# Recurrent layer: a running bias multiplied as two fp32r parts behind the state tiles, instead of as one fp32 product ahead of them

## The chip, the cores and the metric

The kernel runs on one core of a Trainium2 chip. The metric is the device time of one execution in microseconds (us). TensorE (PE in the rows), VectorE (DVE), ScalarE (ACT) and GpSimd (POOL) each run their own list of instructions in order and meet at semaphores.

## The reference, cut to what matters

The reference is a block of four layers over 16 sequences of 256 tokens with 128 channels: attention (A), a feed-forward layer with routed experts (B), a recurrent layer (C), and the feed-forward layer again (D). The change is in C, which carries a matrix `W` and a bias `bb` for each head from one chunk of 64 tokens to the next:

```python
def step(carry, inp):
    W, bb = carry
    xq_c, xk_c, xv_c = inp
    ...
    Z1 = xk_c @ W + bb
    mu = Z1.mean(-1, keepdims=True)
    std = jnp.sqrt(Z1.var(-1, keepdims=True) + EPS)
    x_hat = (Z1 - mu) / std
    ...
    dW = jnp.einsum('bhkc,bhkd->bhcd', eta * xk_c, grad_x)
    db = (eta * grad_x).sum(-2, keepdims=True)
    Wn, bn = (W - dW, bb - db)
    Zq = xq_c @ Wn + bn
    ...
    return ((Wn, bn), out)
_, outs = jax.lax.scan(step, (W0, b0), (cq, ck, cv))
```

## The kernel before, in words

The sequences are taken in 8 pairs. A pair goes through the four layers, and the next pair follows; nearly all of it is the same program eight times. In layer C a pair has 4 chunks, and each chunk is done in two halves of 8 heads, which gives `STEPS = 8` steps `n`. Columns `half(n)` of a 1024-wide tile belong to step `n`, so steps `n` and `n + 2` use the same half and the same heads.

The state `W` stays in PSUM banks 4 and 5. `update(n)` on TensorE adds the gradient `eg` to it, ScalarE copies the result into the SBUF tile `Wst` in two instructions (`states_copy`, L1089, semaphore `w_copied`), and `states` (L863 to L874) multiplies keys or queries with it, in eight small products. The bias is not kept as a sum: GpSimd adds the gradients of all tokens of a half into `Est` (L1631, semaphore `e_sum`), and TensorE multiplies `Est` with the constant `sum64`, which adds up the 64 tokens of each sequence and lays the sum under all of them (L867, before the eight products). This bias product is fp32. There are two kinds of `states`: `keys_states(n + 1)` writes the `Z1` of the next step (semaphore `z_ps`), and `query_states(n - 1)` the `Zq` of the last one (`q2_ps`). A pair has six of the first kind (the first two steps use `first_states`) and eight of the second.

Round `n` of TensorE's loop (L942) is, from the third on: `update(n - 1)`, `transposed(n - 3)`, `keys(n)`, `keys_states(n + 1)`, `output(n - 3)` (the output projection), `query_states(n - 1)`, `target(n + 1)`. Rounds 1 and 2 have projections of keys and queries (`keysT`, `queriesT`) in place of some of these, and the last round, `n = 8`, is `update(7)`, `transposed(6)`, `query_states(7)`, after which transposes of the next layer's normalised input follow.

On ScalarE a squaring of `Z1` follows `z_ps` and one of `Zq` follows `q2_ps` (L1095); on VectorE the row sums of the squares (L1487, in step `n` for `Zq` of `n - 2` and then for `Z1` of `n + 1`) give the variances. A step on VectorE runs from the scaling of `Z1` (L1514) over the gradient to `eg` (L1538), which needs `gc` from GpSimd (L1621 after VectorE's L1525, and L1625). GpSimd's order in a step is: two small factors `ra` (L1618, L1619), the two passes over `gc`, the residual of an earlier step, and the sum `Est`.

The code writes the order of each engine by hand; there is no scheduler. The type `fp32r` is TensorE's reduced form of fp32, and `by_parts` (L578) already multiplies projections as three fp32r products of a rounded part and a remainder.

Of the kernel before, what the change touches and what calls it, by code (L numbers as in the profile page):

```python
# [8 lines left out]
P = 128  # L9
PAIRS = BATCHES // 2  # L10
CHUNK = 64
# [21 lines left out]
fp32 = mybir.dt.float32  # L33
# [54 lines left out]
def hybrid_block(nc, t, out, layers="ABCD"):  # L88

    def sb(name, shape, dt=fp32):  # L90
        return nc.alloc_sbuf_tensor(name, shape, dt).ap()
# [98 lines left out]
    Wst = sb("Wst", [P, 2, HP, P])  # L190
    Est = sb("Est", [P, N])
    outT = sb("outT", [P, HP, P])
# [83 lines left out]
    def half(n):  # L276
        return slice(n % 2 * HALF, (n % 2 + 1) * HALF)
# [12 lines left out]
    with nc.Block() as block:  # L290
# [15 lines left out]
        def _(act):  # L306
# [11 lines left out]
            act.wait_ge(ld_small, 16 * (len(small) - SMALL_POOL))  # L318
            act.wait_ge(ld_small_pool, 16 * SMALL_POOL)

        @block.gpsimd
# [188 lines left out]
    def at(name, count):  # L510

        return count + turn[0] * PER_PAIR[name]
# [9 lines left out]
    with nc.Block() as block:  # L522
# [15 lines left out]
        def _(pe):  # L538
# [285 lines left out]
            def ttt():  # L824
# [37 lines left out]

                def states(bank, xT, n, full, updates):  # L863

                    o = PS[:, bank, :]
                    pe.wait_ge(S["e_sum"], at("e_sum", updates))
                    pe.matmul(o, sum64, Est[:, half(n)], start=True, stop=False, skip_group_check=True)  # L867
                    pe.wait_ge(S["w_copied"], at("w_copied", 2 * updates))
                    for h in range(4):
                        for b in range(2):  # L870
                            a, hp = n // 2 * P + b * CHUNK, n % 2 * 4 + h
                            last = pe.matmul(o[b * CHUNK:(b + 1) * CHUNK, h * P:(h + 1) * P], xT[:, hp, a:a + CHUNK],  # L872
                                             Wst[:, b, hp, :], start=False, stop=True, skip_group_check=True)
                    last.then_inc(full, 1)  # L874
# [4 lines left out]

                def keys_states(n):  # L880
                    states(n % 2, xkT, n, S["z_ps"], n - 1)

# [59 lines left out]
                for n in range(1, STEPS + 1):  # L942
# [14 lines left out]
                    elif n < LAST:  # L957
                        transposed(n - 3)
                        keys(n)
                        keys_states(n + 1)  # L960
                        output(n - 3, slot("y", n - 3)).then_inc(S["ring_full"], 1)
                        query_states(n - 1)
# [600 lines left out]
        def _(pool):  # L1563
            steps = [0]

            def link(ins):
                steps[0] += 1
                ins.then_inc(S["pool_step"], 1)
                pool.wait_ge(S["pool_step"], steps[0])
# [26 lines left out]
            def ttt(l):  # L1596
                def col(ap, n):

                    return ap[:, n % 2 * 8:n % 2 * 8 + 8]
# [4 lines left out]
                def residual(n):  # L1604
# [3 lines left out]
                    pool.tensor_tensor(x[:, c, :], x[:, c, :], yo, ALU.add).then_inc(S["res"], 1)  # L1608

                pool.wait_ge(S["xn_ready"], at("xn_ready", CHUNKS * (l + 1)))  # L1610
                pool.tensor_tensor(x, x, beo_rep.unsqueeze(1).to_broadcast([P, CHUNKS, CH]), ALU.add).then_inc(S["res"], 1)  # L1611
                pool.wait_ge(S["eta_ready"], at("eta_ready", 1))
                pool.wait_ge(S["w_init"], at("w_init", 1))
                for n in range(STEPS):
# [3 lines left out]
                    pool.tensor_tensor(col(ra, n), col(rs, n), eta[:, own], ALU.mult)  # L1618
                    link(pool.tensor_tensor(col(ra64, n), col(rs, n), eta64[:, own], ALU.mult))  # L1619
                    pool.wait_ge(S["s1_ready"], at("s1_ready", n + 1))  # L1620
                    pool.tensor_tensor(heads(gc), heads(gxh), bc(s1, n), ALU.subtract)  # L1621
# [6 lines left out]
                    pool.wait_ge(S["eg_ready"], at("eg_ready", n + 1))  # L1628
                    if n >= 2:
                        pool.wait_ge(S["q2_ps"], at("q2_ps", n - 1))  # L1630
                    pool.tensor_tensor(Est[:, hf], Est[:, hf], eg[:, hf], ALU.add).then_inc(S["e_sum"], 1)  # L1631
                residual(LAST - 2)
# [44 lines left out]
```

## Time and profile before

| what | value |
|---|---|
| time, median of 3 runs | 1541.5 us (1539.33 to 1543.96) |
| the profiled execution's own time | 1537.48 us |
| its span, first to last instruction | 1535.7 us |
| busy: TensorE, VectorE, ScalarE, GpSimd | 1403.9, 1103.4, 685.7, 399.4 us |
| mean granted TensorE clock | 0.974 |

Busy time is summed over the whole span, in which stages with different limits follow one another. A TensorE product counts from its start to its modelled end, and products overlap, so the distance from one start to the next tells more than a duration.

### The profile page before, as it was taken

To read this page: it belongs to the slowest core of one execution; us is meant where nothing else is said; L and a number is where in the kernel's file an instruction comes from. 1 tells how busy PE (TensorE), PEld (TensorE's weight loads), DVE (VectorE), ACT (ScalarE), POOL (GpSimd) and SP (SyncE) were. 2 spreads that over 40 slices of the span, in tenths; PEclk is the share of its full clock that TensorE was granted. 3 is DMA by queue.
4 is the path that set the end of the run, shared out by engine and by line. 5 is a ranking of instruction groups with operands and counts; after the bars stand their busy time and mean duration, and the time that the engine had idled before them with its cause. 6 is when DMAs were issued, how large, how long until landed. Compare 5 with 4: busy or idle time off the path is not lost.

```text
span 1535.7 us, 27317 instructions
## 1 busy us (share of the span) xinstructions
PE 1403.9 (91%) x10557; PEld 970.7 (63%) x10597; DVE 1103.4 (72%) x3090; ACT 685.7 (45%) x1279; POOL 399.4 (26%) x586
## 2 busy tenths in 40 slices
PE   3499989999899998999999998999989999999998
PEld 2266666666666666666666666666666666666665
DVE  2767876769666796668776787676976679666785
ACT  3134544345433554336543454434543355433652
POOL 2031431124220350204402143112512035020440
PEclk9799999999999999999999999999999999999999
DMA  7000000000000000000000000000000000000000
GB/s 209 8 1 1 2 8 8 1 1 1 8 8 1 1 1 8 8 1 1 2 15 1 1 2 8 8 1 1 2 8 8 1 1 2 8 8 1 2 1 7
DMA packets 21424, 13.96 MB, mean 9 GB/s; under 512 B 8080, under 2 KB 20160, under 8 KB 21296
## 3 DMA queue, kind: packets, MB, share of 16 engines
q1 hardware_dynamic: 17136, 7.30, 1.9%
q10 hardware_dynamic: 3664, 3.55, 0.8%
q8 instruction: 84, 1.38, 0.4%
q0 software_dynamic: 496, 1.37, 0.3%
q14 instruction: 44, 0.36, 0.1%
HBM read 10.11 MB, written 2.10 MB: 8 GB/s over the span
## 4 chain that ended last, share of the span: by engine, by line
PE 78%; DVE 12%; ACT 3%; issue 1%; DMA 0%; SPq 0%
PE PS L793 10%; PE PS L580 9%; PE PS L872 7%; PE PS L582 7%; PE PS L581 7%; PE PS L867 6%; PE PS L923 4%; PE PS L542 3%; PE PS L902 3%; PE PS L912 2%; PE PS L784 2%; PE PS L851 2%; PE PS L607 2%; PE PS L859 1%; PE PS L662 1%
## 5 line engine op out<-in xcount | busy, mean ns | idle before, releaser
L793 PE MATMUL PS<-wdT,region 128*128 128x128 f32 x1152 | 163.7, 286 | 12.0 <-DVE region L1458 9.0
L793 PEld LDWEIGHTS PS<-wdT,region 128*128 128x128 f32 x1152 | 138.7, 191 | 48.6 <-DVE region L1458 20.6
L872 PEld LDWEIGHTS PS<-Wst,region 128*64 128x64 f32 x1792 | 95.5, 136 | 84.9 <-issue 42.5
L1059 ACT ACTIVATE region<-PS 128x512 f32<-128x512 f32 x144 | 86.1, 598 | 140.0 <-PE PS L582 139.8
L1458 DVE TENSOR_TENSOR region<-region,PS 128x512 f32<-128x512 f32 x128 | 87.9, 687 | 63.2 <-PE PS L784 63.2
L872 PE MATMUL PS<-Wst,region 128*64 128x128 f32 x1792 | 122.6, 279 | 0.0
L1095 ACT ACTIVATE region<-PS 128x512 f32<-128x512 f32 x128 | 76.4, 597 | 100.6 <-PE PS L872 100.4
L1450 DVE TENSOR_TENSOR region<-region,PS 128x512 f32<-128x512 f32 x144 | 97.9, 680 | 28.2 <-ACT region L1059 27.0
L1621 POOL TENSOR_TENSOR region<-region,s 128x512 f32<-128x512 f32 x64 | 66.7, 1043 | 197.2 <-DVE s L1525 197.2
L1487 DVE TENSOR_REDUCE var<-region 128x8 f32<-128x512 f32 x128 | 86.9, 679 | 42.1 <-ACT region L1095 42.1
L867 PE MATMUL PS<-Est,sum 128*128 128x512 f32 x224 | 115.0, 595 | 0.0
L1089 ACT ACTIVATE Wst<-PS 64x512 f32<-64x512 f32 x128 | 75.7, 591 | 45.6 <-PE PS L902 42.9
L1631 POOL TENSOR_TENSOR Est<-Est,region 128x512 f32<-128x512 f32 x64 | 81.9, 1280 | 40.2 <-DVE region L1538 40.2
L542 PE MATMUL PS<-band,identb 128*128 128x512 bf16 x272 | 79.8, 422 | 9.9 <-PEq L455 7.0
L1079 ACT ACTIVATE region<-PS 128x512 f32<-128x512 f32 x128 | 75.5, 596 | 26.1 <-PE PS L582 19.9
L1575 POOL TENSOR_TENSOR region<-region,bq_rep 128x88 f32<-128x88 f32 x32 | 12.1, 378 | 287.0 <-ACT region L1020 287.0
L923 PE MATMUL PS<-wo,outT 128*128 128x128 f32 x512 | 74.9, 292 | 11.7 <-ACT outT L1079 11.7
L923 PEld LDWEIGHTS PS<-wo,outT 128*128 128x128 f32 x512 | 66.0, 202 | 18.7 <-ACT outT L1079 15.9
L1611 POOL TENSOR_TENSOR x<-x,beo_rep 128x512 f32<-128x512 f32 x8 | 10.1, 1268 | 250.8 <-DVE xn L1219 250.8
L580 PE MATMUL PS<-xnT,wgT 128*128 128x512 f32 x144 | 66.1, 459 | 2.6
L1625 POOL TENSOR_TENSOR region<-region,ra 128x512 f32<-128x512 f32 x64 | 66.7, 1042 | 5.0
L1637 POOL TENSOR_TENSOR region<-x,xn 128x512 f32<-128x512 f32 x16 | 20.3, 1268 | 170.4 <-DVE xn L1219 170.4
(313 smaller groups left out, 3373.0 us busy)
## 6 DMA issues: line engine op xcount, KB each, us to landing
x<-L_attn_a_x SPq DMA_DIRECT2D x16, 128.0 KB, 2.8
out<-region SPq DMA_DIRECT2D x16, 128.0 KB, 2.5
region<-L_attn_b_wq ACTq DMA_DIRECT2D x1, 512.0 KB, 5.0
region<-L_ffn_Wg SPq DMA_DIRECT2D x1, 512.0 KB, 5.9
region<-L_ffn_Wu SPq DMA_DIRECT2D x1, 512.0 KB, 15.1
region<-L_attn_b_wk ACTq DMA_DIRECT2D x1, 512.0 KB, 7.8
region<-L_ffn_Wd SPq DMA_DIRECT2D x1, 512.0 KB, 21.6
region<-L_attn_b_wv ACTq DMA_DIRECT2D x1, 512.0 KB, 10.9
```

What stands on the lines that cost most here:

```text
L542: pe.matmul(PS[:, bank, :], identb, band[:, 0:512], start=True, stop=True)
L580: pe.matmul(o, lhs[:, 0], rhs[:, 0], start=start, stop=False)
L581: pe.matmul(o, lhs[:, 1], rhs[:, 0], start=False, stop=False)
L582: return pe.matmul(o, lhs[:, 0], rhs[:, 1], start=False, stop=True)
L793: last = pe.matmul(PS[:, 0, c * P:(c + 1) * P], hid[k][:, c * P:(c + 1) * P], wdT[:, order[k], :], start=(k == 0 and c == 0), stop=(k == B ...
L867: pe.matmul(o, sum64, Est[:, half(n)], start=True, stop=False, skip_group_check=True)
L872: last = pe.matmul(o[b * CHUNK:(b + 1) * CHUNK, h * P:(h + 1) * P], xT[:, hp, a:a + CHUNK], Wst[:, b, hp, :], start=False, stop=True, skip ...
L923: last = pe.matmul(o[:, 0:CH], outT[:, h, :], wo[:, h, :], start=(h == k and not first and n != LAST), stop=(h == k + 3 and n != LAST - 1))
L1059: act.activation(sg[k % 3], PS[:, 2 + k % 2, :], ACT.Silu).then_inc(S["sg_ready"], 1)
L1450: dve.tensor_tensor(hid[k], sg[k % 3], PS[:, 4 + k % 2, :], ALU.mult).then_inc(S["t_done"], 1)
L1458: dve.tensor_tensor(hid[k], hid[k], PS[:, 6 + k % 2, :], ALU.mult).then_inc(S["hid_ready"], 1)
L1487: dve.reduce_sum(col(dst, n), heads(src), AX.X).then_inc(S[ready], 1)
```

## The change

The bias is prepared by GpSimd in two parts: `Eparts[:, 0]` is `Est` rounded to fp32r, `Eparts[:, 1]` what the rounding left. TensorE multiplies both with an fp32r copy of `sum64`, and does it after the eight products with the state instead of before them; in `keys_states` of rounds 3 to 6 the output projection is put between the two (`between`). The two `query_states` of the last steps (`updates >= LAST`) keep the fp32 product with `Est` itself, but also after the eight products. On GpSimd the parts of step `n - 1` are made in step `n`, behind `ra` and `ra64`, and only their end raises `e_sum`; the sum `Est` now waits for its own completion before GpSimd goes on.

```diff
-    Est = sb("Est", [P, N])
+    Est, Eparts = sb("Est", [P, N]), sb("Eparts", [P, 2, N], fp32r)
+    sum64r = sb("sum64r", [P, P], fp32r)
...
+            act.activation(sum64r, sum64, ACT.Copy)
...
-                def states(bank, xT, n, full, updates):
+                def states(bank, xT, n, full, updates, between=None):
 
                     o = PS[:, bank, :]
-                    pe.wait_ge(S["e_sum"], at("e_sum", updates))
-                    pe.matmul(o, sum64, Est[:, half(n)], start=True, stop=False, skip_group_check=True)
                     pe.wait_ge(S["w_copied"], at("w_copied", 2 * updates))
                     for h in range(4):
                         for b in range(2):
                             a, hp = n // 2 * P + b * CHUNK, n % 2 * 4 + h
-                            last = pe.matmul(o[b * CHUNK:(b + 1) * CHUNK, h * P:(h + 1) * P], xT[:, hp, a:a + CHUNK],
-                                             Wst[:, b, hp, :], start=False, stop=True, skip_group_check=True)
+                            pe.matmul(o[b * CHUNK:(b + 1) * CHUNK, h * P:(h + 1) * P], xT[:, hp, a:a + CHUNK],
+                                      Wst[:, b, hp, :], start=h == 0, stop=False, skip_group_check=True)
+                    if between:
+                        between()
+                    pe.wait_ge(S["e_sum"], at("e_sum", updates))
+                    if updates >= LAST:
+                        last = pe.matmul(o, sum64, Est[:, half(n)], start=False, stop=True, skip_group_check=True)
+                    else:
+                        pe.matmul(o, sum64r, Eparts[:, 0, half(n)], start=False, stop=False, skip_group_check=True)
+                        last = pe.matmul(o, sum64r, Eparts[:, 1, half(n)], start=False, stop=True, skip_group_check=True)
                     last.then_inc(full, 1)
...
-                        keys_states(n + 1)
-                        output(n - 3, slot("y", n - 3)).then_inc(S["ring_full"], 1)
+                        keys_states(n + 1, lambda: output(n - 3, slot("y", n - 3)).then_inc(S["ring_full"], 1))
...
+                def parts(n):
+
+                    if n >= LAST - 1:
+                        return
+                    if n >= 2:
+                        pool.wait_ge(S["q2_ps"], at("q2_ps", n - 1))
+                    link(pool.tensor_copy(Eparts[:, 0, half(n)], Est[:, half(n)]))
+                    pool.tensor_tensor(Eparts[:, 1, half(n)], Est[:, half(n)], Eparts[:, 0, half(n)].bitcast(fp32),
+                                       ALU.subtract).then_inc(S["e_sum"], 1)
...
                     link(pool.tensor_tensor(col(ra64, n), col(rs, n), eta64[:, own], ALU.mult))
+                    if n:
+                        parts(n - 1)
...
-                    if n >= 2:
-                        pool.wait_ge(S["q2_ps"], at("q2_ps", n - 1))
-                    pool.tensor_tensor(Est[:, hf], Est[:, hf], eg[:, hf], ALU.add).then_inc(S["e_sum"], 1)
+                    total = pool.tensor_tensor(Est[:, hf], Est[:, hf], eg[:, hf], ALU.add)
+                    if n >= LAST - 1:
+                        total.then_inc(S["e_sum"], 1)
+                    else:
+                        link(total)
```

TensorE, round 3, from the end of `keys(3)` to the start of `target(4)`, before (`PS<-Wst` are the products with the state, `PS<-Est,sum` the bias, `wqo` and `wo` the output projection):

```order
L851 MATMUL PS<-ident,region 128x128 x3
L867 MATMUL PS<-Est,sum 128x512 [waits e_sum]
L872 MATMUL PS<-Wst,region 64x128 [waits w_copied]
L872 MATMUL PS<-Wst,region 64x128 x7
L920 MATMUL PS<-wqo,xnT 128x128 [waits ring_free]
L923 MATMUL PS<-wo,outT 128x128 [waits ring_free]
L923 MATMUL PS<-wo,outT 128x128 x3
L867 MATMUL PS<-Est,sum 128x512 [waits e_sum,xh2_ready]
L872 MATMUL PS<-Wst,region 64x128 [waits w_copied]
L872 MATMUL PS<-Wst,region 64x128 x7
L859 MATMUL PS<-gbe,onesb 128x512 [waits grad_ready]
```

The same place of the change (lines are those of the changed file):

```order
L853 MATMUL PS<-ident,region 128x128 x3
L872 MATMUL PS<-Wst,region 64x128 [waits w_copied]
L872 MATMUL PS<-Wst,region 64x128 x7
L928 MATMUL PS<-wqo,xnT 128x128 [waits ring_free]
L931 MATMUL PS<-wo,outT 128x128 [waits ring_free]
L931 MATMUL PS<-wo,outT 128x128 x3
L880 MATMUL PS<-Eparts,sum64r 128x512 [waits e_sum]
L881 MATMUL PS<-Eparts,sum64r 128x512
L872 MATMUL PS<-Wst,region 64x128 [waits w_copied,xh2_ready]
L872 MATMUL PS<-Wst,region 64x128 x7
L880 MATMUL PS<-Eparts,sum64r 128x512 [waits e_sum]
L881 MATMUL PS<-Eparts,sum64r 128x512
```

The wait for `w_copied` now stands directly behind `keys(3)`, and the instruction that completes `Z1` stands behind the output projection.

TensorE, the last round of a pair, from the end of `transposed(6)` to the first transpose of the next layer, before:

```order
L912 MATMUL PS<-ident,region 128x128 x3
L867 MATMUL PS<-Est,sum 128x512 [waits e_sum,xh2_ready]
L872 MATMUL PS<-Wst,region 64x128 [waits w_copied]
L872 MATMUL PS<-Wst,region 64x128 x7
L565 MATMUL PS<-ident,xn 128x128 [waits xn_ready]
```

The same place of the change:

```order
L920 MATMUL PS<-ident,region 128x128 x3
L872 MATMUL PS<-Wst,region 64x128 [waits w_copied,xh2_ready]
L872 MATMUL PS<-Wst,region 64x128 x7
L878 MATMUL PS<-Est,sum 128x512 [waits e_sum]
L567 MATMUL PS<-ident,xn 128x128 [waits xn_ready]
```

Here the product is still the fp32 one, and it has moved from ahead of the wait for `w_copied` to the end.

GpSimd, from the sum of step 1 to the first pass over `gc` in step 2, before:

```order
L1631 TENSOR_TENSOR Est<-Est,region 128x512 [waits eg_ready]
L1618 TENSOR_TENSOR ra<-rs,eta 128x8 [waits rs_ready]
L1619 TENSOR_TENSOR ra<-rs,eta 128x8
L1621 TENSOR_TENSOR region<-region,s 128x512 [waits s1_ready,pool_step]
```

The same place of the change:

```order
L1648 TENSOR_TENSOR Est<-Est,region 128x512 [waits eg_ready]
L1635 TENSOR_TENSOR ra<-rs,eta 128x8 [waits rs_ready,pool_step]
L1636 TENSOR_TENSOR ra<-rs,eta 128x8
L1623 CAST Eparts<-Est 128x512 [waits pool_step]
L1624 TENSOR_TENSOR Eparts<-Est,Eparts 128x512 [waits pool_step]
L1640 TENSOR_TENSOR region<-region,s 128x512 [waits s1_ready]
```

A cast and a subtraction of 128x512 stand in the queue between the small factors and `gc`.

## Rows read from the trace of the kernel before

**Rows 1.** Page, parts 1 and 5: engine, busy us; line, count, busy, mean ns.

```profile
PE 1403.9 (91%) x10557; PEld 970.7 (63%) x10597; DVE 1103.4 (72%) x3090; ACT 685.7 (45%) x1279; POOL 399.4 (26%) x586
...
L867 PE MATMUL PS<-Est,sum 128*128 128x512 f32 x224 | 115.0, 595 | 0.0
```

**Rows 2.** Stage view, rounds 3 to 6: length, busy us by engine, PEclk.

```profile
172.10:203.40 31.30, 31.30 (x358) 21.07 (x356) 28.80 (x56) 17.97 (x37) 16.49 (x26) 1.00 0.01 2
```

**Rows 3.** Timeline of TensorE, round 1: start, us, engine, line, operation.

```profile
154.58 1.02 PE L867 MATMUL PS<-Est,sum 128*128 128x512 f32 x2
155.53 1.09 PE L872 MATMUL PS<-Wst,region 128*64 128x128 f32 x16
156.56 0.51 PE L580 MATMUL PS<-xnT,wk 128*128 128x512 f32 x1
156.90 0.39 PE L581 MATMUL PS<-xnT,wk 128*128 128x512 f32 x1
...
157.37 0.40 PE L580 MATMUL PS<-xnT,wk 128*128 128x512 f32 x1
```

**Rows 4.** Timeline of TensorE, rounds 2 and 3.

```profile
162.66 0.69 PE L902 MATMUL PS<-region,xk 64*64 64x64 f32 x32
...
172.09 0.69 PE L902 MATMUL PS<-region,xk 64*64 64x64 f32 x32
...
175.63 0.49 PE L920 MATMUL PS<-wqo,xnT 128*128 128x128 f32 x2
...
176.84 1.02 PE L867 MATMUL PS<-Est,sum 128*128 128x512 f32 x2
```

**Rows 5.** Timeline of GpSimd, steps 1, 3 and 4.

```profile
153.64 0.20 POOL L1619 TENSOR_TENSOR ra<-rs,eta 128x8 f32<-128x8 f32 x1
...
179.22 1.28 POOL L1631 TENSOR_TENSOR Est<-Est,region 128x512 f32<-128x512 f32 x1 [0.46 <-DVE region L1538]
...
180.62 0.20 POOL L1619 TENSOR_TENSOR ra<-rs,eta 128x8 f32<-128x8 f32 x1
183.43 1.04 POOL L1621 TENSOR_TENSOR region<-region,s 128x512 f32<-128x512 f32 x1 [2.61 <-DVE s L1525]
```

**Rows 6.** Source view of line 1640: duration ns min/median/max.

```profile
L1640 POOL COPY Est<-b_start x8: 1036/1037/1045, 107.7 to 1385.3; 128x1024 f32<-128x1024 f32 x8
```

**Rows 7.** Timeline of ScalarE, rounds 2 and 3.

```profile
163.42 1.21 ACT L1089 ACTIVATE Wst<-PS 64x512 f32<-64x512 f32 x2
...
175.74 0.60 ACT L1095 ACTIVATE region<-PS 128x512 f32<-128x512 f32 x1 [0.25 <-PE PS L872]
```

**Rows 8.** Timeline of VectorE, steps 3 and 4.

```profile
176.86 0.68 DVE L1487 TENSOR_REDUCE var<-region 128x8 f32<-128x512 f32 x1
...
178.45 0.69 DVE L1538 TENSOR_TENSOR region<-PS,region 128x512 f32<-128x512 f32 x1 [0.30 <-POOL region L1625]
...
184.63 0.68 DVE L1487 TENSOR_REDUCE var<-region 128x8 f32<-128x512 f32 x1
...
186.21 0.69 DVE L1538 TENSOR_TENSOR region<-PS,region 128x512 f32<-128x512 f32 x1 [0.30 <-POOL region L1625]
```

**Rows 9.** Timeline, all engines, round 8 and what follows.

```profile
210.61 0.69 PE L902 MATMUL PS<-region,xk 64*64 64x64 f32 x32
...
211.37 1.21 ACT L1089 ACTIVATE Wst<-PS 64x512 f32<-64x512 f32 x2 [0.32 <-PE PS L902]
...
211.73 1.07 PE L867 MATMUL PS<-Est,sum 128*128 128x512 f32 x2
...
212.74 1.09 PE L872 MATMUL PS<-Wst,region 128*64 128x128 f32 x16
...
213.88 0.60 ACT L1095 ACTIVATE region<-PS 128x512 f32<-128x512 f32 x1 [0.49 <-PE PS L872]
214.51 0.69 DVE L1487 TENSOR_REDUCE var<-region 128x8 f32<-128x512 f32 x1 [1.47 <-ACT region L1095]
...
220.10 0.29 DVE L1548 TENSOR_TENSOR x<-x,PS 128x128 f32<-128x128 f32 x1 [3.09 <-PE PS L923]
```

More of the change, by code:

```diff
@@ L878, in first_states, with keys_states @@
                     by_parts(PS[:, n, :], xnT2[:, :, 0:P], wz[:, :, half(n)], start=False).then_inc(S["z_ps"], 1)
-                def keys_states(n):
-                    states(n % 2, xkT, n, S["z_ps"], n - 1)
+                def keys_states(n, between=None):
+                    states(n % 2, xkT, n, S["z_ps"], n - 1, between)
                 def query_states(n):
```

## The prediction

> **What bounds the kernel now.** The page comes first. TensorE is busy 91% of the span, and the bias product has 224 records of a modelled 595 ns, two for each of 112 products (14 `states` a pair, 8 pairs) [rows 1]. Read alone, this says that a cheaper product pays in full. So the stage has to be looked at next. In rounds 3 to 6 of the first pair TensorE has no visible gap at the full clock (PEclk 1.00), but VectorE too is busy 28.80 of 31.30 us [rows 2]. The timelines then tell which of the two sets the pace. VectorE's step, from one L1538 to the next, lasts 7.76 us (178.45 to 186.21), and its only stop is 0.30 us at L1538, for GpSimd's `gc` [rows 8]; four such steps of 7.77 us lead from 178.45 to the last `eg` at 209.52. VectorE never waits for TensorE there; TensorE follows a little behind it. A shorter TensorE round therefore gains nothing in these steps, and only what VectorE or the tail of the pair waits for counts: the moment when `Z1` is complete (then ScalarE's square and VectorE's L1487) and, in the last round, when `Zq` is.
>
> **The prices.** The old bias product takes 0.95 us from its start to that of the state products, these take 1.03 us, and fp32r products of 512 columns 0.34 us (the first behind fp32) and some 0.235 us (the following: 156.56 to 156.90, and 157.37 for three) [rows 3]. A pair of fp32r products is then 0.34 + 0.235 = 0.57 us, 0.38 us less than before, and between 0.47 us (both follow fp32r) and 0.67 us (0.1 us more before a following mode change) at the bounds. 96 of the 112 products change so, 16 stay fp32 and only move.
>
> On GpSimd a 128x512 subtraction has its like in the sum, 1.28 us; a hop from one instruction to one that waits for it is about 0.1 us (L1538 ends at 179.14, the sum starts at 179.22) [rows 5, 8]. The cast to fp32r has no row. The nearest is the copy of 128x1024 in 1037 ns [rows 6]; half of that is 0.52 us, and with a fixed part as long as the 0.20 us of a 128x8 operation [rows 5] it is 0.62 us. I take 0.62, since a cast has one input like the copy; the bounds are 0.52 and 1.28 us (a two-input pass). The Trainium skill, GPSIMD Engine Reference, § 3.1 "Elementwise — side-by-side cycle accounting", states 769 ns measured for 512 elements in a tight one-input loop at about 1.8 cycles an element; by that estimate the cast would be 0.15 us dearer and the sum below 10.4 us instead of 9.2, and no row here shows a cast on GpSimd.
>
> **Round 1.** The parts of step 0 queue on GpSimd behind the small factors of step 1, which ended at 153.84 [rows 5]. With a hop for the sum's new wait, one ahead of the cast, 0.62, a hop, 1.28 and a hop, `e_sum` comes at 153.84 + 0.2 + 0.62 + 0.1 + 1.28 + 0.1 = 156.14. TensorE, which now starts the state products at 154.58 and ends them at 155.61, waits until then and is done at 156.71, where it was at 156.56 [rows 3]: +0.15 us, with `keysT` and the next `Z1`'s square queued behind the wait. `query_states(0)` later in the round has everything in time and gives back 0.38. `update(1)` comes at 162.66 - 0.23 = 162.43 [rows 4].
>
> **Round 2.** Before, the bias product covered the wait for `Wst`, whose copies end at 164.63, 1.97 us after `update` begins [rows 4, 7]. Now TensorE stands still until 162.43 + 1.97 + 0.1 = 164.50, works 1.03 us and only then does the pair: `Z1` at 166.10, against 165.75 before (1.12 us after the copies). +0.35; `query_states(1)` gives back 0.38; `update(2)` starts at 172.09 - 0.03 = 172.06 [rows 4].
>
> **Round 3 and the steady steps.** Here three things stand ahead of the completed `Z1`: the wait for `Wst` (172.06 + 1.97 + 0.1), the state products (1.03) and now also the output projection, 1.21 us from 175.63 to 176.84 [rows 4], then the pair: 176.94. Before, it was complete at 175.63. ScalarE's square follows after 0.11 us and lasts 0.60 [rows 7], so VectorE's L1487 can start at 177.68 instead of 176.86 [rows 8]. Of these 0.82 us the 0.30 us for which L1538 waited anyway are cover; the rest delays L1538 by 0.52 us. If that cover were gone, each step would pay it.
>
> In the following steps `update` can start 0.77 us after L1538 (0.69 and a hop) since TensorE's round has become shorter than VectorE's step. Counted from L1538, the square is done at 0.77 + 1.97 + 0.1 + 1.03 + 1.21 + 0.57 + 0.71 = 6.36 us, where L1487 stood at 184.63 - 178.45 = 6.18 [rows 8]. 0.2 us late is within the 0.30: no further loss, and no gain. GpSimd's parts end, again counted from L1538, at 2.37 + 0.2 + 0.62 + 0.1 + 1.28 = 4.57 us (the small factors end at 180.82), and `gc` started at 4.98 us after an idle time of 2.61 [rows 5, 8]: hidden, with 0.4 us to spare. So the last `eg` is some 0.5 us late.
>
> **The last round.** TensorE was the later one here: `update(7)` started at 210.61 [rows 9], when `eg` (209.52 + 0.69 and a hop) could have been used at 210.3. With the `eg` 0.5 us late it starts at 210.8: +0.2. Then comes the largest term. Before, the fp32 bias product ran from 211.73 to 212.74, just while ScalarE copied `Wst` (211.37 to 212.58), and the state products followed at once [rows 9]. Now the state products wait for the same copies, and the whole 0.95 us of fp32 product follows them. It stays fp32, so it saves nothing, and behind it are only waiters: ScalarE's square (213.88), VectorE's L1487, which had been idle 1.47 us for it, the normalisation queued behind that, the transposes, and the end of the layer at 220.10 [rows 9]. All of it moves by 0.2 + 0.95 = 1.15 us.
>
> **The sum.** 1.15 us for each of 8 pairs is +9.2 us; the fp32r copy of `sum64` in the prologue is one ScalarE instruction in a wait. On the profiled execution's own 1537.5 us (span 1535.7 and 1.8 around it) that gives 1546.7. The median of the runs was 1541.5, 4.0 above that execution, and I forecast against it: 1550.7 us.
>
> The bounds: if `eg` is not late, and `update(7)` comes at 210.3, the pair loses 0.95 - 0.3 = 0.65, in all +5. If the cast takes 1.28 us, `e_sum` in round 1 is 0.66 later, which reaches `eg` of step 3 in full, and in steps 4 to 6 the parts end at 5.23 us, 0.25 past the moment at which `gc` started, so that these three steps lose 0.25 each: `eg` is 0.52 + 0.66 + 0.75 = 1.93 late, `update(7)` 1.6, and the pair loses 2.55, in all +20. The likeliest case alone: 1546 to 1556.
>
> **Rivals.**
> *TensorE is the bound.* For it: 31.30 busy of 31.30 us [rows 2], and the chain of waits that leads through its products. Then 96 times 0.38 us, less 8 times 0.95 for the last round, is 36.5 - 7.6 = 29 us faster: 1512.5. Against it: VectorE's 0.30 us of idle time per step are all that could be recovered there, and they are owed to GpSimd [rows 8]. The Trainium skill, FP8 and Floating Point Precision, section "TensorE Precision Notes", has true fp32 as four passes through the array; the rows agree (0.95 against 0.235), and by that rule two single passes would win wherever TensorE sets the pace.
>
> *No change.* The savings of the first two rounds reach `eg`: 4 times 0.38 without the waits that I count against them is 1.5 us earlier, which would turn the 0.52 late into 1.0 early; `update(7)` could then come at most 0.3 to 0.7 earlier, and 0.95 - 0.7 leaves +2 us in all, 1543.5. It decides if the parts are ready before 155.6 and the state copies come earlier than I follow them. For it: these rounds are where VectorE does wait for TensorE. Against: three prices with hops would all have to be too high.
>
> *GpSimd becomes the bound.* A cast as dear as a two-input pass pushes `gc`: +20 us, 1562, as worked out above. It decides from a cast of about 1.0 us, when the 0.4 us to spare are used up. For it: the cast is shown nowhere. Against: the copy's rate.
>
> **How the numbers follow.** My forecast 0.55, the dear cast 0.12, no change 0.18, TensorE as the bound 0.15. A change of 0.3% (4.6 us) is about what can be told from none. So slower 0.67, same 0.18, faster 0.15. The range leaves out the faster case below and little above: 1536 to 1562.
>
> **What would show it.** In the profile after: bias products in fp32r about 0.57 us a pair; a stop of some 0.5 us on TensorE ahead of the state products in every round; L1487 of step 3 waiting some 0.8 us for ScalarE, and VectorE's steps after it still 7.77 us; GpSimd's cast at about 0.6 us; in round 8 an fp32 product behind the state products, and the layer 1.15 us longer. I am wrong if the steps after round 3 become shorter than 7.7 us, if `gc` starts behind the subtraction, or if round 8's product finds cover.

## The result, and the profile after

The kernel after takes 1549.78 us (median of 4 runs, 1548.99 to 1550.79), the kernel before 1541.95 us beside it (4 runs, 1539.33 to 1543.96): ratio 1.006, 95% interval [1.0038, 1.0081]. The change makes the kernel slower by more than the 0.3% that can be told from none. The profiled execution took 1549.35 us, with a span of 1547.6 us.

In the kernel after, L872 are the products with the state, L878 the fp32 bias product, L880 and L881 the fp32r pair, L910 `update`, L928 and L931 the output projection, L1096 the copies to `Wst`, L1102 the squares, L1494 the sums of squares, L1545 `eg`, L1640 the first pass over `gc`. Its page, parts 1 and 4 (busy us by engine; shares of the chain that ended last):

```profile
PE 1386.8 (90%) x10557; PEld 974.5 (63%) x10597; DVE 1106.0 (71%) x3090; ACT 683.7 (44%) x1280; POOL 492.3 (32%) x682
...
PE 61%; DVE 21%; ACT 7%; issue 3%; POOL 3%; DMA 0%; SPq 0%; DVEq 0%; POOLq 0%
```

TensorE is 17.1 us less busy than in [rows 1], GpSimd 92.9 us more, and the time is longer all the same: the busy sums say nothing of the end. The groups by line (count, busy us, mean ns, idle us before and its releaser) give the prices:

```profile
L872 PE MATMUL PS<-Wst,region 128*64 128x128 f32 x1792 | 122.6, 279 | 26.3 <-ACT Wst L1096 23.5
...
L1494 DVE TENSOR_REDUCE var<-region 128x8 f32<-128x512 f32 x128 | 87.2, 681 | 51.1 <-ACT region L1102 51.1
...
L1624 POOL TENSOR_TENSOR Eparts<-Est,Eparts 128x512 fp32r<-128x512 f32 x48 | 61.3, 1277 | 3.8
L880 PE MATMUL PS<-Eparts,sum64r 128*128 128x512 f32 x96 | 47.2, 491 | 2.5 <-POOL Eparts L1624 2.5
...
L1623 POOL CAST Eparts<-Est 128x512 fp32r<-128x512 f32 x48 | 29.4, 612 | 3.1
...
L878 PE MATMUL PS<-Est,sum 128*128 128x512 f32 x32 | 18.0, 645 | 0.0
```

The cast takes 612 ns. The parts hold TensorE up for only 2.5 us in all; ahead of the state products it now stands still for 26.3 us, where before it had no idle time, and nearly all of that is for the copies to `Wst`. The wait of VectorE's sums for ScalarE's squares, that is, for a completed `Z1` or `Zq`, grew to 51.1 us. In the kernel before it was 42.1:

```profile
L1487 DVE TENSOR_REDUCE var<-region 128x8 f32<-128x512 f32 x128 | 86.9, 679 | 42.1 <-ACT region L1095 42.1
```

The stage view of rounds 3 to 6 (length, busy us by engine, granted clock), moved by 1 us for a reason told below, answers to [rows 2]:

```profile
173.10:204.40 31.30, 29.72 (x369) 21.37 (x371) 28.82 (x56) 17.56 (x37) 24.03 (x37) 1.00 0.01 2
```

TensorE now has 1.6 us without work there, and VectorE is as busy as it was (28.82 against 28.80): the products became cheaper where VectorE sets the pace.

**Where the time went.** The rows of the two kernels can only be laid side by side once their origins are. The first GpSimd instruction of layer C starts at 139.62 us before and at 140.69 after, and the stretch 70 to 72 us of the prologue shows why, first before, then after:

```profile
70.00:72.00 2.00, 1.96 (x9) 1.15 (x7) 0.77 (x2) 0.44 (x1) 0.00 (x0) 1.00 0.00 0
```

```profile
70.00:72.00 2.00, 2.00 (x6) 1.19 (x5) 0.00 (x0) 0.60 (x1) 0.00 (x0) 0.50 0.00 0
```

The granted clock (the number after the five engines) is still at its lower level there. This is not the change's: in the kernel before with a filler at the end of layer C (below), which is the same program up to there, layer C starts at 141.24, and in the changed kernel with a second cast (below) at 139.70. So 1.07 us is taken off every time of the first pair after. Layer C, from the start of that instruction to the start of the last addition to `x`, lasts 80.48 us before and 81.75 to 81.77 after in the pairs that no fall of the clock disturbs: **+1.27 us, 10.2 us in eight pairs.**

TensorE in rounds 1 to 3 after, for [rows 3, 4]:

```profile
155.74 1.09 PE L872 MATMUL PS<-Wst,region 128*64 128x128 f32 x16
157.12 0.50 PE L880 MATMUL PS<-Eparts,sum64r 128*128 128x512 f32 x1 [0.29 <-POOL Eparts L1624]
157.46 0.40 PE L881 MATMUL PS<-Eparts,sum64r 128*128 128x512 f32 x1
157.69 0.39 PE L582 MATMUL PS<-xnT,wk 128*128 128x512 f32 x1
...
163.49 0.69 PE L910 MATMUL PS<-region,xk 64*64 64x64 f32 x32
...
165.51 1.09 PE L872 MATMUL PS<-Wst,region 128*64 128x128 f32 x16 [0.74 <-ACT Wst L1096]
...
173.15 0.69 PE L910 MATMUL PS<-region,xk 64*64 64x64 f32 x32
...
175.17 1.09 PE L872 MATMUL PS<-Wst,region 128*64 128x128 f32 x16 [0.31 <-ACT Wst L1096]
176.19 0.49 PE L928 MATMUL PS<-wqo,xnT 128*128 128x128 f32 x2
176.52 1.06 PE L931 MATMUL PS<-wo,outT 128*128 128x128 f32 x8
177.33 0.48 PE L880 MATMUL PS<-Eparts,sum64r 128*128 128x512 f32 x1
177.65 0.40 PE L881 MATMUL PS<-Eparts,sum64r 128*128 128x512 f32 x1
177.98 1.09 PE L872 MATMUL PS<-Wst,region 128*64 128x128 f32 x16
```

The stops at 165.51 and 175.17 are for `Wst`, where before the fp32 product stood in the wait, and in round 3 the pair is the last of four things. VectorE (for [rows 8]):

```profile
178.71 0.69 DVE L1494 TENSOR_REDUCE var<-region 128x8 f32<-128x512 f32 x1 [0.73 <-ACT region L1102]
...
180.04 0.69 DVE L1545 TENSOR_TENSOR region<-PS,region 128x512 f32<-128x512 f32 x1
...
187.81 0.69 DVE L1545 TENSOR_TENSOR region<-PS,region 128x512 f32<-128x512 f32 x1 [0.26 <-POOL region L1644]
...
195.59 0.69 DVE L1545 TENSOR_TENSOR region<-PS,region 128x512 f32<-128x512 f32 x1
```

It stops 0.73 us for the square, `eg` of step 3 is at 178.97 on the clock of before (178.45 there: 0.52 late), and its steps stay 7.77 us. GpSimd in step 4 (for [rows 5]):

```profile
182.59 0.61 POOL L1623 CAST Eparts<-Est 128x512 fp32r<-128x512 f32 x1
183.28 1.28 POOL L1624 TENSOR_TENSOR Eparts<-Est,Eparts 128x512 fp32r<-128x512 f32 x1
184.96 1.04 POOL L1640 TENSOR_TENSOR region<-region,s 128x512 f32<-128x512 f32 x1 [0.41 <-DVE s L1532]
```

The parts end 0.41 us before `gc` can start: hidden. Round 8 and what follows, all engines (for [rows 9]):

```profile
211.93 0.69 PE L910 MATMUL PS<-region,xk 64*64 64x64 f32 x32
...
212.68 1.21 ACT L1096 ACTIVATE Wst<-PS 64x512 f32<-64x512 f32 x2 [0.46 <-PE PS L910]
...
214.04 1.09 PE L872 MATMUL PS<-Wst,region 128*64 128x128 f32 x16 [0.66 <-ACT Wst L1096]
...
215.06 1.13 PE L878 MATMUL PS<-Est,sum 128*128 128x512 f32 x2
216.22 0.60 ACT L1102 ACTIVATE region<-PS 128x512 f32<-128x512 f32 x1 [1.23 <-PE PS L878]
216.85 0.69 DVE L1494 TENSOR_REDUCE var<-region 128x8 f32<-128x512 f32 x1 [2.19 <-ACT region L1102]
...
218.06 0.33 PE L567 MATMUL PS<-ident,xn 128*128 128x128 f32 x1 [1.87 <-DVE xn L1226]
...
222.44 0.29 DVE L1555 TENSOR_TENSOR x<-x,PS 128x128 f32<-128x128 f32 x1 [3.09 <-PE PS L931]
```

From the start of the state products to the square it is 2.18 us; before it was 213.88 - 212.74 = 1.14. So the fp32 product behind them costs 1.04 us. `update(7)` starts at 210.86 on the clock of before, 0.25 late, and the state products 0.23 late; 1.04 and 0.23 are the 1.27.

**The rest of the difference.** The spans of the two profiled executions lie 11.9 us apart: 1.07 in the prologue, 9.8 in the eight layers C, 1.0 in all the rest. The 9.8 are less than eight times 1.27 because some layers C of either kernel are 1.2 to 2.1 us longer: 4 of 8 before, by 6.1 us together, 3 of 8 after, by 5.6. In each of these the clock falls just behind TensorE's stop of 1.87 to 1.89 us ahead of the transposes, which every pair of both kernels has. In the fourth pair after:

```profile
766.00:768.00 2.00, 0.13 (x2) 0.09 (x2) 1.26 (x4) 0.90 (x2) 0.00 (x0) 1.00 0.00 0
768.00:770.00 2.00, 2.00 (x15) 1.89 (x16) 1.17 (x4) 0.00 (x0) 0.00 (x0) 0.82 0.00 0
770.00:772.00 2.00, 1.36 (x7) 0.96 (x5) 0.00 (x0) 0.60 (x1) 0.00 (x0) 0.50 0.00 0
...
774.00:776.00 2.00, 1.78 (x5) 0.67 (x5) 1.27 (x5) 0.96 (x2) 0.02 (x1) 0.50 0.00 0
```

TensorE does nothing until 767.9, and then its last products of the layer run at 0.50, that is at 1.2 instead of 2.4 GHz. The third pair has the same stop and stays at 1.00. A second fall recurs outside layer C: in every kernel of this document the clock falls in the attention between two layers C, for a shorter or a longer time. From the last addition of one layer C to the start of the next it is 100.5 to 100.9 us with the shorter fall and 101.6 to 102.4 with the longer; before and after have four longer ones of seven each. Neither fall has a part in the working of the change, but they move every comparison by some microseconds, as the experiments show.

### The profile page after: what moved, and what is told of

Its sections match the earlier page's. It is cut to its first block, busy times and chain, and to the rows that moved or that the text cites. A ratio compares the mean times of both kernels' runs of the same rounds, so it can differ in the third digit from the quotient of the medians.

```text
span 1547.6 us, 27397 instructions
## 1 busy us (share of the span) xinstructions
PE 1386.8 (90%) x10557; PEld 974.5 (63%) x10597; DVE 1106.0 (71%) x3090; ACT 683.7 (44%) x1280; POOL 492.3 (32%) x682
## 4 chain that ended last, share of the span: by engine, by line
PE 61%; DVE 21%; ACT 7%; issue 3%; POOL 3%; DMA 0%; SPq 0%; DVEq 0%; POOLq 0%
PE PS L795 10%; PE PS L582 6%; PE PS L872 5%; PE PS L584 5%; PE PS L583 5%; PE PS L931 3%; PE PS L544 3%; ACT Wst L1096 3%; PE PS L786 2%; PE PS L910 2%; PE PS L880 2%; PE PS L609 2%; DVE var L1494 1%; ACT region L1102 1%; PE PS L664 1%
## 5 line engine op out<-in xcount | busy, mean ns | idle before, releaser
L872 PE MATMUL PS<-Wst,region 128*64 128x128 f32 x1792 | 122.6, 279 | 26.3 <-ACT Wst L1096 23.5
L872 PEld LDWEIGHTS PS<-Wst,region 128*64 128x64 f32 x1792 | 95.7, 136 | 61.2 <-ACT Wst L1096 32.5
L1102 ACT ACTIVATE region<-PS 128x512 f32<-128x512 f32 x128 | 76.5, 597 | 120.2 <-PE PS L881 103.2
L1494 DVE TENSOR_REDUCE var<-region 128x8 f32<-128x512 f32 x128 | 87.2, 681 | 51.1 <-ACT region L1102 51.1
L1582 POOL TENSOR_TENSOR region<-region,bq_rep 128x88 f32<-128x88 f32 x32 | 12.1, 379 | 288.5 <-ACT region L1027 288.5
L1096 ACT ACTIVATE Wst<-PS 64x512 f32<-64x512 f32 x128 | 75.9, 593 | 47.3 <-PE PS L910 44.3
L1640 POOL TENSOR_TENSOR region<-region,s 128x512 f32<-128x512 f32 x64 | 66.9, 1045 | 86.2 <-DVE s L1532 85.3
L931 PE MATMUL PS<-wo,outT 128*128 128x128 f32 x512 | 74.6, 292 | 11.7 <-ACT outT L1086 11.7
L931 PEld LDWEIGHTS PS<-wo,outT 128*128 128x128 f32 x512 | 65.9, 201 | 19.0 <-ACT outT L1086 19.0
L1016 ACT ACTIVATE std<-mv,eps_ln 128x4 f32<-128x4 f32 (+1 forms) x24 | 7.1, 297 | 129.1 <-DVE mv L1218 129.1
```

The lines of the kernel that those rows point to most:

```text
L931: last = pe.matmul(o[:, 0:CH], outT[:, h, :], wo[:, h, :], start=(h == k and not first and n != LAST), stop=(h == k + 3 and n != LAST - 1))
L1096: act.activation(Wst[rows, :, k:k + 4, a * AD:(a + 1) * AD], PS[rows, 4:6, k * AD:(k + 4) * AD].rearrange("p b (h d) -> p b h d", d=AD), A ...
L1102: act.activation(dst, PS[:, bank, :], ACT.Square).then_inc(S[done], 1)
L1494: dve.reduce_sum(col(dst, n), heads(src), AX.X).then_inc(S[ready], 1)
```

## The experiments

**Theory.** Where TensorE waits for `Wst`, a product ahead of the wait costs nothing if its own operand is ready, and one behind it costs its whole length wherever `Z1` or `Zq` is waited for. So the change loses by its order (the last fp32 product, the pair of round 2, the output projection between), not by GpSimd's work. **Rivals.** The parts on GpSimd are exposed; or TensorE's total work decides. Times below are medians with their ratio to the kernel before run beside them; "layer C" is that of an undisturbed pair.

**The two halves of the change apart.** First the order alone, fp32 kept and no parts made:

```diff
-                    if updates >= LAST:
-                        last = pe.matmul(o, sum64, Est[:, half(n)], start=False, stop=True, skip_group_check=True)
-                    else:
-                        ...
+                    last = pe.matmul(o, sum64, Est[:, half(n)], start=False, stop=True, skip_group_check=True)
...
-                    if n:
-                        parts(n - 1)
```

> The move without the split: the bias is one fp32 product with Est, behind the state products and (rounds 3 to 6) the output projection; GpSimd makes no parts and raises e_sum with the sum, as before the change. Theory A: TensorE's round is then 2.02 (update to state products) + 1.03 + 1.0 + 0.95 + 1.03 + 0.95 + 1.21 = 8.2 us and longer than VectorE's 7.77, so TensorE is the bound, 0.4 us in each of 4 rounds; rounds 1 to 3 lose 4 times 0.38: 3.3 us a pair, 27 us more than the change, 1577 us, 1.022 of before (1.015 to 1.028). Theory B (the parts are the cost): faster than the change, about 1.000.

Measured: 1578.04 us, 1.0254 [1.021, 1.0297]; layer C 85.34; the steps, from one `eg` to the next, 8.3 to 8.5 us. Rounds 3 to 6 and one of VectorE's sums (L1490 here):

```profile
172.10:203.40 31.30, 30.08 (x350) 20.09 (x349) 27.08 (x52) 15.87 (x33) 14.51 (x24) 1.00 0.01 2
```

```profile
188.61 0.69 DVE L1490 TENSOR_REDUCE var<-region 128x8 f32<-128x512 f32 x1 [0.69 <-ACT region L1098]
```

VectorE does 1.7 us less work in the same length of time than before, and waits for the square in each step from 3 to 6: here TensorE's round, with its waits, is the longer one. The order alone costs 39 us by the ratio (36 from 1541.95).

Then the split alone, products ahead of the state products and the output projection behind. In this diff and those below, `bias(first)` waits for `e_sum` and issues the bias product or the pair; `first` says that it opens the accumulation:

```diff
+                    ahead = True
...
+                    if ahead:
+                        bias(True)
                     pe.wait_ge(S["w_copied"], at("w_copied", 2 * updates))
...
-                        keys_states(n + 1, lambda: output(n - 3, slot("y", n - 3)).then_inc(S["ring_full"], 1))
+                        keys_states(n + 1)
+                        output(n - 3, slot("y", n - 3)).then_inc(S["ring_full"], 1)
```

> The split without the move: GpSimd makes the parts as in the change, TensorE multiplies them as the fp32r pair, but ahead of the state products, where the fp32 product stood, and the output projection stands behind keys_states again. Theory A: in rounds 3 to 6 TensorE stops for e_sum, which comes 4.6 us after L1545 where it was wanted at some 2.3; Z1 is then complete 6.3 us after L1545, VectorE's L1494 is late by 0.77 us, 0.30 of which are cover, so the steps last some 8.2 us instead of 7.77, and round 1 waits 1 us longer; round 2 gains 0.57 and the last round 0.75, since their products run under the wait for Wst again. Layer C of an undisturbed pair: 81.75 of the change + 2.2, between 83 and 85 us; about 1.016 of before. Theory C (TensorE is the bound and the split is its gain): faster than before, since 96 products are 0.38 us shorter.

Measured: 1552.79 us, 1.0066 [1.0043, 1.0088]; layer C about 82.5; steps 8.33 us. A loss, smaller than expected: the last `eg` comes 2 us later than before, but the last round runs as before. TensorE waits for the parts in each step:

```profile
183.64 0.50 PE L874 MATMUL PS<-Eparts,sum64r 128*128 128x512 f32 x1 [0.91 <-POOL Eparts L1632]
```

So each half loses by itself. The parts come too late for a product that stands ahead, and a product behind is too long as fp32; together they lose 10.2 us.

**A second cast**, which makes GpSimd's part 0.7 us longer:

```diff
                     link(pool.tensor_copy(Eparts[:, 0, half(n)], Est[:, half(n)]))
+                    link(pool.tensor_copy(Eparts[:, 0, half(n)], Est[:, half(n)]))
```

> The change, with GpSimd's cast done twice (0.61 us and a hop, 0.69 us more in the queue ahead of gc in steps 1 to 6). Theory A: GpSimd's parts are hidden in steps 2 and 3, and nearly so in steps 4 to 6, where gc waits 0.41 us for VectorE in the change. With 0.69 us more, round 1 is late by 0.69 us in full, and steps 4 to 6 by 0.28 us each: 1.5 us a pair, 12 us more than the change, 1562 us, 1.013 of before (1.009 to 1.017), with VectorE's steps 4 to 6 at 8.05 us. Theory B (the parts are already exposed): 0.69 us in each of 6 steps and 8 pairs, 33 us more, 1.027. Theory C: no difference.

Measured: 1557.16 us, 1.0113 [1.0072, 1.0155]; layer C 83.54 in all pairs, 1.78 more than after; steps 8.15 us. The 1.78 make 14.2 us in eight pairs, while the medians lie 7.4 apart. In the profiled execution, at 1551.25 the shortest of four, no layer C fell in clock; the other three have no trace, so how the clock entered their times is not shown.

```profile
183.64 1.27 POOL L1625 TENSOR_TENSOR Eparts<-Est,Eparts 128x512 fp32r<-128x512 f32 x1
185.02 1.05 POOL L1641 TENSOR_TENSOR region<-region,s 128x512 f32<-128x512 f32 x1
```

`gc` now starts behind the subtraction without a wait. The 0.41 us of cover are real and GpSimd is at their edge: the second cast delays `eg` by 0.67 us in round 1, and then three steps by 0.38 each.

**The output projection behind the fp32r pair:**

```diff
-                        keys_states(n + 1, lambda: output(n - 3, slot("y", n - 3)).then_inc(S["ring_full"], 1))
+                        keys_states(n + 1)
+                        output(n - 3, slot("y", n - 3)).then_inc(S["ring_full"], 1)
```

> The change, with the output projection behind keys_states again instead of between its state products and its bias. Theory A: Z1 of round 3 is complete 1.2 us earlier, VectorE's L1494 there no longer waits 0.73 us, L1545 of step 3 waits for gc again and comes 0.55 us earlier than in the change, the steps after it last 7.77 us as before, and the 0.55 reaches the end, since update(7) waits for eg: 8 times 0.55 is 4.4 us, 1545.4 us, 1.0025 of before (1.001 to 1.005). Theory B: no difference, 1.006. Theory C: slower than the change, if the output projection filled a stop of TensorE there (at most 0.1 us a round, 4 rounds, 8 pairs: 3 us, 1.008).

Measured: 1542.38 us, 1.0023 [1.0003, 1.0043]. The last `eg` comes 0.58 us earlier and layer C is 81.45, only 0.30 less: `update(7)` is then held by TensorE, as it was before the change. Eight times 0.30 is 2.4 us, less than half of what lies between the kernels (7.4 by the medians, 5.7 by the ratios); only one layer C in eight fell in clock here, against three after, which is 3.7 us. So the ratio expected was met with a gain in the layer of about half the size expected, and the rest is luck with the clock.

**The last two fp32 products ahead again:**

```diff
+                    ahead = updates >= LAST
...
+                    if ahead:
+                        bias(True)
                     pe.wait_ge(S["w_copied"], at("w_copied", 2 * updates))
...
+                    if not ahead:
+                        last = bias(False)
```

> The change, with the two fp32 bias products of the last two query_states put back ahead of the state products; all else as changed. Theory A (a product that ends a wait now stands behind it): in the last round the fp32 product runs again while ScalarE copies Wst, so the layer ends 1.04 us earlier than in the change (it stood between 215.06 and 216.2 there), in round 7 nothing is gained since eg sets update(7). 8 times 1.0 is 8 us: 1541.5 us, 1.001 of the kernel before (0.999 to 1.003), with L1494 of the last round waiting some 1.2 us instead of 2.19. Theory B (GpSimd's parts, queued ahead of gc, are the cost): no difference from the change, 1.006. Theory C (TensorE is the bound): nearly none, since TensorE does the same work.

Measured: 1549.4 us, 1.0069 [1.0044, 1.0093]: the time expected was missed by 8 us. The trace shows the mechanism working nonetheless:

```profile
213.99 1.10 PE L873 MATMUL PS<-Est,sum 128*128 128x512 f32 x2
...
215.02 1.09 PE L883 MATMUL PS<-Wst,region 128*64 128x128 f32 x16
...
216.16 0.60 ACT L1109 ACTIVATE region<-PS 128x512 f32<-128x512 f32 x1 [0.51 <-PE PS L883]
```

From the state products to the square it is 1.14 us again, and layer C is 80.98 in the first two pairs, 0.77 less than after. (Not the full 1.04: the fp32 product starts behind `transposed`, at 213.99, and so ends some 0.4 us after the copies, which are done at 214.57.) But in the other six pairs layer C is 82.6: the clock falls there, and six of seven falls in the attention are longer ones.

**Both of these together:**

> The change with both repairs: the last two fp32 products ahead of the state products and the output projection behind keys_states; the 96 fp32r pairs stay behind the state products. Theory A: eg of step 7 as in the kernel before (69.9 us after the start of layer C), update(7) no longer late behind TensorE, so layer C of an undisturbed pair lasts 80.2 to 80.5 us (80.48 in the kernel before, 81.75 in the change). Time: 0.997 to 1.000 of before, if as many pairs have a fallen clock at the end of layer C as there (4 of 8 in its profile). Theory C: some 29 us faster, 0.98.

Measured: 1544.53 us, 1.0011 [0.9987, 1.0034]. Layer C is 80.45 in the two undisturbed pairs, as expected and as before the change; six of eight fell, and the time is a little worse than expected. The two corrections take off the whole 1.3 us by which the change had lengthened the layer.

**The clock held.** Eight small bf16 products into PSUM bank 4, which is free after the last copy, fill TensorE's stop ahead of the transposes (`keep_clock` is a helper that the kernel already has); first in the kernel after:

```diff
                         query_states(n - 1)
+                        keep_clock(4, 8)
```

> The change, with eight constant bf16 products of 512 columns (1.7 us) behind query_states(7), in the 1.87 us in which TensorE stands still before the transposes; they compute nothing that is used. Of the first four kernels the profile shows pairs whose layer C is 1.2 to 2.1 us longer than the others, with the granted clock at 0.50 for some us just behind that stop: 4 of 8 pairs in the kernel before, 3 in the change, 6 in e1_last_ahead. Theory A with a clock: the stop is what the fall follows, no pair shows it here, all eight layers C last 81.75 us; about 6 us less than the change, 1.002 of before (1.000 to 1.004). If the stop has nothing to do with it: no difference from the change, 1.006.

Measured: 1542.85 us, 0.9996 [0.9978, 1.0014]; layer C 81.72 to 81.74 in all eight pairs. The fourth pair, at the place shown above:

```profile
765.50:767.50 2.00, 2.00 (x10) 0.69 (x7) 0.85 (x3) 0.76 (x2) 0.00 (x0) 1.00 0.00 0
767.50:769.50 2.00, 1.85 (x15) 1.57 (x15) 1.59 (x5) 0.14 (x1) 0.00 (x0) 1.00 0.00 0
769.50:771.50 2.00, 1.31 (x12) 1.08 (x11) 0.00 (x0) 0.60 (x1) 0.00 (x0) 1.00 0.00 0
```

The falls in the attention remain (five longer of seven). Its 12 runs lie between 1540.73 and 1543.36. The 27 runs of the kernel before beside them lie between 1535.9 and 1550.6, and go with the clock: its mean over the execution is 0.975 in the shortest and 0.963 in the longest. The equal time is no rehabilitation of the change, since the filler helps the kernel before as well. The same line there:

> The kernel before, with only the eight bf16 products behind the last query_states. If the clock's fall behind the last stop is the filler's whole effect: recurrent layer 80.48 us in all eight pairs, no stretch of low clock behind it, and 6 to 9 us less than before (ratio 0.994 to 0.996), so the changed kernel with the same filler is 10 us slower than this one. If the filler disturbs TensorE in the last round, the layer gets longer by its 0.5 us a pair and the ratio is 0.998 to 1.001.

Measured: 1532.01 us, 0.9936 [0.9913, 0.9959]; layer C 80.45 to 80.48 in all eight pairs. Its 7 runs spread over 5.5 us, the 12 of the kernel before beside them over 12.1. With the clock held at the end of layer C in both, the change costs 1542.85 - 1532.01 = 10.8 us by the medians, which come from two chips, and 9.2 by the ratios, each to the kernel before on its own chip; 8 x 1.27 = 10.2 is seen in layer C. The layer is the cleanest measure of the change.

**The last product ahead, with the clock held:**

> The change, with the last two fp32 products ahead of the state products as in e1_last_ahead, and the filling products of e8_fill. Theory A with a clock: e1_last_ahead gained 0.77 us in each undisturbed pair (80.98 against 81.75) and lost it to the fallen clock in 6 pairs; with the clock held, all eight layers C last 80.98 us, 6 us less than e8_fill: 0.998 of before (0.996 to 1.000). If the place of the last product gains nothing: the same as e8_fill.

Measured: 1534.13 us, 0.9941 [0.9918, 0.9964]; layer C 80.98 to 81.04 in all pairs: 8.7 us below the kernel after with the filler, of which 8 x 0.73 = 5.8 in layer C. What the experiment with the last two products ahead left out of sight is there once the clock is held. The time is better than expected by what lies outside the layer: in the profiles 3.4 us lie between the layers C, where two of seven falls in the attention are longer ones here and five in the kernel after with the filler. Whether they are fewer for a reason is not shown.

**All corrections together:** the last products ahead, the output projection behind, the pair of round 2 ahead, the filler. The diff is against the kernel with both corrections above:

```diff
-                    ahead = updates >= LAST
+                    ahead = updates >= LAST or (xT is xkT and n == 3)
...
+                        keep_clock(4, 8)
```

> The changed kernel with the last two fp32 products ahead of their state products, the output projection behind the state products of the round, the fp32r pair of the third round's keys_states ahead of its state products, and eight small bf16 products behind the last query_states that keep TensorE's clock. If the products that stand between a wait and its release are the whole cost: recurrent layer 79.7 to 80.5 us in every pair (80.45 without the fp32r move, and that move's 0.5 to 0.7 us if it reaches the end), and a time of 1525 to 1534 us, ratio 0.987 to 0.994. If exposed parts or casts cost anything beside them, the layer stays at 81 us or over and the time at 1534 us or over.

Measured: 1525.03 us (6 runs, 1523.79 to 1528.04), 0.9899 [0.9871, 0.9927], the fastest version. Layer C is 80.00 to 80.04 in all pairs. In round 2 the pair stands in the wait for `Wst`:

```profile
164.52 0.48 PE L874 MATMUL PS<-Eparts,sum64r 128*128 128x512 f32 x1
164.84 0.40 PE L875 MATMUL PS<-Eparts,sum64r 128*128 128x512 f32 x1
165.50 1.09 PE L883 MATMUL PS<-Wst,region 128*64 128x128 f32 x16 [0.27 <-ACT Wst L1105]
```

The 0.44 us that step 3 gains so reach the end in full. Against the kernel before with the same filler this is 7.0 us; layer C explains 8 x 0.45 = 3.6 of them. The other 3.4 lie in the attention, where one of seven falls is a longer one here and four in the kernel before with the filler; two profiles do not tell whether these are fewer for a reason. So the two parts, placed well, are worth about 0.45 us a pair, while the filler is worth some 9 us.

## Why the prediction was right or wrong

Times on the clock of the kernel before (1.07 us taken off):

- **What bounds.** Right: VectorE's steps stay at 7.77 us with TensorE 1.6 us idle in four of them. The rival with TensorE as the bound falls here. It holds in the kernel with the order alone, where steps are 8.3 us, so the split does gain (28 us by the medians, 1578.04 to 1549.78, and 30 by the ratios), but only what the order had lost.
- **Prices.** The fp32r pair takes 0.57 us where fp32r follows (157.12 to 157.69), as predicted, and 0.65 where fp32 products follow (177.33 to 177.98), within the bounds. The cast takes 0.612 us, predicted 0.62. The Trainium skill, GPSIMD Engine Reference, § 3.1 "Elementwise — side-by-side cycle accounting", states 769 ns for 512 elements in a one-input loop; the measured 612 ns decide for this cast, and the sum by the page (10.4 us instead of 9.2) rests on a cost that isn't there.
- **Round 1.** `Z1` complete at 156.62, predicted 156.71; `update(1)` at 162.42, predicted 162.43. TensorE waited 0.29 us for the parts, until 156.05, so the rival without a change, which needed them before 155.6, lacked its condition.
- **Round 2.** State products at 164.44, predicted 164.50; `update(2)` at 172.08, predicted 172.06. That the pair behind the wait costs here was shown by putting it ahead: 0.44 us.
- **The stop ahead of the state products.** Forecast as some 0.5 us in every round. It is 0.74 us in round 2, 0.31 in rounds 3 to 7 and 0.66 in the last one, so in the steady rounds this was too long; nothing in the sum hung on it.
- **Round 3.** The sum at 177.64, predicted 177.68; `eg` 0.52 late, as predicted. Putting the output projection behind took 0.58 off. The 0.4 us to spare on GpSimd is 0.41, and the second cast showed what lies beyond it. VectorE's cover of 0.30 us was nearly used up in the steady steps, as the 0.2 late in the prediction said: step 5 waits only 0.06 for `gc`.
- **The last round.** `update(7)` 0.25 late, predicted 0.2. The exposed fp32 product was put at 0.95 us, its distance of issue; it cost 1.04 from the state products to the square. With the 0.23 by which the state products are late, the pair of sequences is 1.27 us longer instead of 1.15, in all 10.2 instead of 9.2. This is the mis-sized term.
- **The base.** The prediction took the median of before, 4.0 us above its profiled execution, as it stood and did not ask why executions differ. Their times go with the mean granted clock (0.975 to 0.963 over the 27 runs). The measured 7.8 us between the medians is less than the 10.2 that layer C shows. The falls of the clock are the likely reason; since one execution of each kernel was profiled, that is inferred. That the forecast of 1550.7 lies 0.9 us from 1549.78 is partly luck: a term 1.0 us too small stands beside some 2.4 us that did not show in the medians.
- **What failed in the expectations.** For the last products ahead I expected 8 us in the time, from a trace in which the same stop went without harm in five pairs of eight. The gain in the layer came, the time did not. For the split alone I expected 1.016 and the layer at 83 us or more; it was 1.0066 and about 82.5.

Open: why the same stop of 1.87 us lets the clock fall in one pair and not in the next, and why six pairs fell with the last product ahead, one with the output projection behind and none with the second cast.

## What to carry to other kernels

Where an engine stops for a copy, ask which of the products queued there needs the copy: one that doesn't belongs ahead of the wait, as long as its own operand is ready by then (round 2's pair), and behind it only where the operand comes later than the copy (the steady steps). A cheaper product paid nothing here where another engine set the pace; follow the moment at which the accumulated result is complete instead. And before comparing medians by a few tenths of a per cent, compare the same stage in the undisturbed repetitions of one trace: here a version whose layer was 0.77 us a pair shorter showed nothing in the median (1549.4 against 1549.78).

## What the hardware showed that I had not expected

TensorE's granted clock fell from 1.00 to 0.50 behind a stop of only 1.87 to 1.89 us, in some of eight equal pairs: none with the second cast, one in two kernels, two with the order alone, three after, four before, six in two kernels. It cost 1.2 to 2.1 us each time, since the layer's last products follow on the critical path. Eight bf16 products in that stop kept it at 1.00 in 8 of 8 pairs, in four kernels, and made the kernel before 8.8 us faster (1540.79 to 1532.01), nearly as much as the whole change costs.
